# Embedding and attention of a transformer block: when weights, bias and mask tiles are requested

### Which function is being tuned?

```python
basis = gram_schmidt(U) @ gram_schmidt(V).T               # 32 columns each, one after the other
x = x + strength * (((x @ basis) @ basis.T[:, :R]) @ resp_w.T + resp_b + safety_bias)
x = rotate_in_fours(x, theta, phi)
scale, shift = split(silu(sin_emb(step)) @ W_ada + b_ada)
x = layernorm(x) * (1 + scale) + shift
q, k, v = x @ Wq + bq, x @ Wk + bk, x @ Wv + bv           # 16 heads of 32
scores = q @ k.T / sqrt(32) + attention_bias              # bias: 2 x 16 x 2048 x 2048, f32
probs = softmax(where(mask, -inf, scores))                # mask: 2 x 1 x 2048 x 2048
x = x + (probs @ v) @ Wo + bo
# then a gated feed-forward and an expert feed-forward
```

### What was edited?

The Ada weight is requested once the sixth dot product is there and the raw query and key weights once the eighteenth is, behind the small tensors. Five of the eight unit tiles and the first mask tile now live from the start; the raw weights (units 0 and 1), the split output weight (units 2 and 3) and x_in (unit 4) are views of them. In passes 5, 6 and 8 of the embedding SyncE's queue requests the bias of units 0 and 1 with the first mask tile, of units 2 and 3, and of unit 4. In attention, the first requests are the first queries and all four heads' keys, and then the second tile's queries and mask and the bias of units 5 to 7.

```diff
+EARLY = 5
@@ constants, gpsimd
-                pool.dma_start(w_ada[:], i.W_ada.rearrange("(c p) n -> p c n", p=P)).then_inc(w_loaded, 16)
                 for dst, src in loads:
                     pool.dma_start(dst, src, allow_slow_non_contiguous=True).then_inc(small_loaded, 16)
+                pool.wait_ge(dots_ready, 6)
+                pool.dma_start(w_ada[:], i.W_ada.rearrange("(c p) n -> p c n", p=P)).then_inc(w_loaded, 16)
+                pool.wait_ge(dots_ready, 18)
                 for n, src in enumerate((i.Wq, i.Wk)):
                     load_weight(keep, pool, n, src)
@@ prepare
-        wo_part = [sb(f"wo_part{w}", [P, C, D], F32R) for w in range(2)]
+        wo_part = keep.wo_part
@@ prepare, sync
+                def load_early(u):
+                    rows = ((u % HG) * S + (u // HG) * P)
+                    sp.dma_start(keep.unit[u][:], i.bias.rearrange("b h q s -> (b h q) s")[rows:rows + P, :]).then_inc(keep.bias_loaded[u], 16)
+
                 for g in range(NG + 1):
+                    if g == 5:
+                        sp.wait_ge(w_low, 4)
+                        load_early(0)
+                        load_early(1)
+                        sp.dma_start(keep.mask0[:], scr.mask[0:P, :]).then_inc(keep.mask0_loaded, 16)
+                    if g == 6:
+                        sp.wait_ge(wo_stored, 32)
+                        load_early(2)
+                        load_early(3)
+                    if g == NG:
+                        load_early(4)
                     for j in range(NQK):
@@ attend
-        mask = [sb(f"mask{t}", [P, S], BF16) for t in range(2)]
-        unit = [sb(f"unit{u}", [P, S]) for u in range(NU)]
+        mask = [keep.mask0, sb("mask1", [P, S], BF16)]
+        unit = keep.unit + [sb(f"unit{u}", [P, S]) for u in range(EARLY, NU)]
...
-        bias_loaded = [k.sem(f"at_bias_loaded{u}") for u in range(NU)]
+        bias_loaded = keep.bias_loaded
-        m_loaded = [k.sem(f"at_m_loaded{t}") for t in range(2)]
+        m_loaded = [keep.mask0_loaded, k.sem("at_m_loaded1")]
@@ attend, sync
-                for r in range(2):
-                    load_q(sp, 0, r, r)
-                    load_mask(sp, 0, r, r)
-                    for h in range(HG):
-                        if r == 0:
-                            load_k(sp, 0, h, 0)
-                        load_bias(sp, 0, r, h)
+                load_q(sp, 0, 0, 0)
+                for h in range(HG):
+                    load_k(sp, 0, h, 0)
+                load_q(sp, 0, 1, 1)
+                load_mask(sp, 0, 1, 1)
+                for u in range(EARLY, NU):
+                    load_bias(sp, 0, u // HG, u % HG)
@@ program
+        span = outer.enter_context(ExitStack())
+        keep.unit = [k.sb(span, f"unit{u}", [P, S]) for u in range(EARLY)]
+        keep.mask0 = k.sb(span, "mask0", [P, S], BF16)
...
+        as_rows = lambda u: keep.unit[u][:].rearrange("p (c n) -> p c n", c=C)
...
-            keep.x_in, keep.x_loaded = sb("x_in", [P, GT, D]), nc.alloc_semaphore(name="x_in_loaded")
-            keep.w_raw = [sb(f"wqkvo_raw{n}", [P, C, D]) for n in range(2)]
+            keep.x_in, keep.x_loaded = as_rows(4), nc.alloc_semaphore(name="x_in_loaded")
+            keep.w_raw = [as_rows(n) for n in range(2)]
+            keep.wo_part = [as_rows(2 + w).bitcast(F32R) for w in range(2)]
```

More of the change, by code:

```diff
@@ L1812, in program @@
         keep.eps5 = k.sb(outer, "eps5", [P, 1])
+        span = outer.enter_context(ExitStack())
+        keep.unit = [k.sb(span, f"unit{u}", [P, S]) for u in range(EARLY)]
+        keep.mask0 = k.sb(span, "mask0", [P, S], BF16)
+        keep.bias_loaded = [nc.alloc_semaphore(name=f"bias_loaded{u}") for u in range(2 * HG)]
+        keep.mask0_loaded = nc.alloc_semaphore(name="mask0_loaded")
+        as_rows = lambda u: keep.unit[u][:].rearrange("p (c n) -> p c n", c=C)
         with ExitStack() as front:
@@ L1832, in program @@
         k.pass_done()
+        span.close()
         with ExitStack() as back:
```

### What did one profiled run look like?

How to read it: one execution, slowest core, us unless ns; L and a number is a source line. 1 busy time by engine, 2 the same in 40 slices (tenths; PEclk the granted TensorE clock), 3 DMA queues, 4 the chain that set the end, 5 groups by cost and what they waited for, 6 DMA issues and landing times. The chain is left out here.

```text
span 4303.7 us, 100470 instructions
## 1 busy us (share of the span) xinstructions
PE 4114.9 (96%) x36439; PEld 3298.8 (77%) x36439; DVE 2893.3 (67%) x5862; ACT 2166.5 (50%) x3119; POOL 2503.5 (58%) x997
## 2 busy tenths in 40 slices
PE   6799979999999999999999998889999999999997
PEld 3477758888888888888888887767777787787876
DVE  6465559999989989999899996734444443344333
ACT  5322248888878888888888885311111111111111
POOL 1332259999999999999999996500000053136312
PEclk8799979999999999999999999989999999999999
DMA  8444389999999999999999986921100021012100
GB/s 291 171 167 152 142 287 348 326 346 333 331 317 336 326 343 337 347 332 335 323 348 338 337 317 211 307 61 38 50 29 29 30 79 64 30 54 88 56 30 30
DMA packets 320838, 905.33 MB, mean 210 GB/s; under 512 B 40016, under 2 KB 146528, under 8 KB 251056
## 3 DMA queue, kind: packets, MB, share of 16 engines
q1 hardware_dynamic: 309584, 867.45, 59.0%
q0 software_dynamic: 11104, 36.02, 2.7%
HBM read 792.18 MB, written 111.16 MB: 210 GB/s over the span
## 5 line engine op out<-in xcount | busy, mean ns | idle before, releaser
L940 POOL TENSOR_TENSOR unit<-unit,mask 128x1920 f32<-128x1920 f32 x512 | 1962.1, 3877 | 156.5 <-DMA unit<-in_bias 82.5
L1096 DVE CUSTOM_DVE_ANT_0 unit<-score_ps,unit 128x1024 f32<-128x1024 f32 x1024 | 1247.4, 1218 | 143.2 <-PE score_ps L961 84.4
L1037 ACT ACTIVATE unit<-unit,neg_max 128x2048 f32<-128x2048 f32 x512 | 1027.8, 2007 | 19.3 <-DVE neg_max L1111 19.3
L976 PE MATMUL turn_ps<-eye,unit 128*128 128x128 f32 x8192 | 999.8, 276 | 0.9 <-ACT unit L1037 0.6
L976 PEld LDWEIGHTS turn_ps<-eye,unit 128*128 128x128 f32 x8192 | 915.1, 142 | 104.3 <-DVE probs_t L1118 29.1
L1044 ACT COPY probs_t<-turn_ps 128x512 f32<-128x512 f32 x1280 | 720.0, 584 | 352.9 <-PE turn_ps L976 352.9
L1607 PE MATMUL ff_fp<-ff_ht,w 128*128 128x512 f32 x3072 | 764.6, 397 | 20.3 <-DVE ff_ht L1714 12.9
L1619 PE MATMUL ff_acc<-w,ff_hid 128*128 128x512 f32 x3072 | 758.4, 396 | 1.2 <-DVE ff_hid L1725 1.2
L1607 PEld LDWEIGHTS ff_fp<-ff_ht,w 128*128 128x128 f32 x3072 | 574.5, 188 | 164.1 <-DVE ff_ht L1714 13.3
L1619 PEld LDWEIGHTS ff_acc<-w,ff_hid 128*128 128x128 f32 x3072 | 576.9, 188 | 141.7 <-issue 1.6
L961 PE MATMUL score_ps<-k_stack,q_stack 128*128 128x512 f32 x2048 | 622.0, 425 | 43.6 <-DVE part_max L1096 27.5
(11 more groups left out here) (216 smaller groups left out, 3205.4 us busy)
## 6 DMA issues: line engine op xcount, KB each, us to landing
unit<-in_bias SPq DMA_DIRECT2D x512, 1024.0 KB, 9.9
mask<-mask_dram SPq DMA_DIRECT2D x128, 512.0 KB, 8.0
q_stack<-q_dram SPq DMA_DIRECT2D x512, 64.0 KB, 5.5
k_stack<-k_dram SPq DMA_DIRECT2D x128, 256.0 KB, 7.9
mask_dram<-mask_bf SPq DMA_DIRECT2D x32, 512.0 KB, 3.9
q_dram<-qk_parts SPq DMA_DIRECT2D x32, 512.0 KB, 3.1
k_dram<-qk_parts SPq DMA_DIRECT2D x32, 512.0 KB, 2.8
ff_res<-x_dram SPq DMA_DIRECT2D x16, 1024.0 KB, 5.7
```

Of the source, the lines that this page charges most:

```text
L940: nc.gpsimd.tensor_tensor(unit[u][:, 0:POOLED], unit[u][:, 0:POOLED], mask[r % 2][:, 0:POOLED], ALU.add).then_inc(unit_masked, 1)
L976: last = nc.tensor.transpose(at[:, kk * P:(kk + 1) * P], src[:, keys], keep.eye[:])
L1037: nc.scalar.activation(unit[u][:], unit[u][:], ACT.Exp, bias=neg_max[:, u:u + 1], accum_out=total[:, t, h:h + 1]).then_inc(exp_done, 1)
L1096: nc.vector.tensor_tensor_reduce(out=unit[u][:, cols], in0=score_ps[half][:], in1=unit[u][:, cols], scale=1.0, scalar=LOWEST, op0=ALU.add, ...
```

### How long did it take before?

| what | before |
|---|---|
| time, median of 3 | 4293.38 us |
| profiled execution: its own time | 4305.39 us |
| profiled execution: span | 4303.7 us |
| mean granted TensorE clock | 0.975 |
| TensorE (PE) busy | 4114.9 us, 96% |
| VectorE (DVE) busy | 2893.3 us, 67% |
| GpSimd (POOL) busy | 2503.5 us, 58% |
| ScalarE (ACT) busy | 2166.5 us, 50% |
| L940, mask added to a unit | x512, 3877 ns each, 1962.1 us |
| its idle time before | 156.5 us, of it 82.5 for the bias |

### What was expected?

GpSimd's mask addition, starved for bias, was taken to pace attention's opening, with GpSimd and transfers at their limit later. Sum: 4293.4 - 18 (opening) - 3 (weight requests) + 2 (embedding) = 4274.4 us; predicted 4274, range 4263 to 4286.

### What happened to the run time?

About level: a run takes 0.32% less time than it did.

| what | before | after |
|---|---|---|
| time, median of 20 runs each | 4293.7 us (4284.49 to 4308.74) | 4283.08 us (4271.96 to 4294.26) |
| ratio of the runs | | 0.9968, 95% interval 0.9958 to 0.9978 |
| profiled execution, its time and span | 4305.39, 4303.7 us | 4294.26, 4292.6 us |

By the ratio the kernel is faster by 0.32%, which on 4293.7 us is 13.7 us (9.4 to 18.0 by the interval). The two medians lie 10.6 us apart, inside that interval. Forecast were 19 us, to 4274.

What follows compares the result with a forecast made beforehand.

Steps and rivals of the forecast that it cites:

- What bounds the opening: Opening of attention: GpSimd's mask addition paces but starves for bias; 27 us by GpSimd alone, but some 8 MB still come.
- The price of the opening: Opening of attention: about 5.8 MB taken out, 16.6 us at 347 GB/s, taken as a gain of 18 us.
- The weight requests: First stage: later requests break up the first jam of mask loads, the same 4 MB comes later; gain 3 us.
- The cost in the embedding: Embedding: bursts of 2.6 and 2.1 MB ahead of query and key stores, mostly hidden by two store buffers; cost 2 us.
- That the gain lasts: Behind the opening: the gain should persist, since GpSimd and the transfers run at their limit and their work is unchanged.

### Why the forecast had the way right and the size too large

The main cause of the measured 13.7 us: before, attention opened with a queue of transfers that lands one piece after another, and 5.8 MB of it (the bias of five units, one mask tile) now land during the embedding. From attention's first request to the ninth unit's mask addition it takes 42.8 us instead of 58.0, 15.2 us less.

The parts were also run by themselves, each beside the unchanged kernel:

- With the early loads and the new order of requests, but the weight requests left where they were, it takes 43.2 us; the ratio of the times is 0.9950 (0.9933 to 0.9968).
- With only two bias tiles and the mask tile early it takes 50.3 us.
- With the new order of requests but nothing loaded early it takes 57.5 us, and the ratio is 0.9989 (0.9975 to 1.0003).
- With the moved weight requests alone it takes 57.6 us, at 0.9995 (0.9981 to 1.0008).

Point by point:

- **What bounds the opening.** The forecast said that GpSimd starves for bias there and that bytes taken out are what counts, with only part of the 27 us of its idle time to be had because keys, the second tiles and values still come. That held, though it put at 8 MB what still comes, and 12.0 MB are moved by the ninth unit's start (42.8 us at 281 GB/s): GpSimd masks four units at once and then waits 10.29 us for the second mask tile, which stands in the queue behind 4 MB of keys.
- **The price of the opening: 18 us forecast, 15.2 measured.** Here a term was mis-sized. The bytes were priced at 347 GB/s, the mean of a stretch in the middle of attention, at 16.6 us, and raised to 18 in view of GpSimd's 27 us. That mean was taken for the transfers' limit, but it mixes shapes. A bias tile (1 MB over 128 partitions) lands every 2.45 to 2.5 us, about 428 GB/s. A key strip (256 KB over 32 partitions) takes 1.2 us, 218 GB/s, while the transfer share shows 1.03 in both. In the stretch of the mean, 650 to 700 us before the change, pieces of the queries of 64 KB landed 0.7 us apart (at 690.3, 691.1 and 691.7), about 91 GB/s. What was moved was the fast kind: five bias tiles of 2.45 and a mask tile of 1.22, together 13.5 us. The landing of the ninth unit's mask tile shows 13.9 for it: 6.4 for two bias tiles and the mask tile, 7.5 for the other three bias tiles. The remaining 1.3 came from the new order, which the forecast had not priced. What stayed was the slow kind: the keys alone fill 568.3 to 586.3.
- **The weight requests: 3 us forecast, none seen.** This step failed. It said that the first stage gains when the weights are asked for later, because that breaks up the jam of mask loads at its start although the same 4 MB comes later. ScalarE's mask casts wait 33.9 us for those loads after, 33.2 before, and in the other three kernels with moved weight requests 35.5 to 42.6, against 32.6 and 32.7 in the other two without. The casts do run up to 11 us ahead early, but the Ada weight brings a wait of 6.13 us and the query and key weights one of 6.69, and the last cast starts at 129.0 us against 128.5. In windows of 50 us the first stage moves its data at a share of 0.78 to 0.89 throughout; that a request of 2 MB therefore costs about the same wherever it is put is an estimate from these waits (33.9 us in sum against 33.2) and was not tested by itself. The time of the kernel with these requests alone (0.9981 to 1.0008) does not exclude 3 us; the marks show no sign of them.
- **The cost in the embedding: 2 us forecast, none seen.** The bursts stand ahead of stores, but TensorE is busy for the whole 50 us of each window with them in it. From GpSimd's first weight cast to attention's first request it took 421.7, 422.0 and 423.2 us in the three kernels that load five bias tiles early, and 422.5, 423.4 and 423.6 in the three that load none. That the gain and the cost, forecast at 3 and 2 us and neither of them seen, nearly cancel in the sum is luck.
- **That the gain lasts.** The time kept 13.7 us (9.4 to 18.0) of the opening's 15.2, so no loss is shown behind it. A single trace could not have said so. Behind the opening GpSimd is 96% busy (1529 of 1600 us from 800 to 2400 us, before the change) at a transfer share of 0.99, and the passage through attention differs from trace to trace: the kernel with only the weight requests moved was 2.6 us behind at the ninth unit and 15.8 us ahead at the last one in its trace, though its ratio is 0.9995.

By the traces the ninth unit starts 14.8 us earlier, 15.2 for the opening minus 0.4 for a later first request, against 18 + 3 - 2 = 19 in the forecast.

What sets the rate of the slow kind is not shown by these runs. They show the rates: 218 GB/s for key strips, 237 with a head's strips in the order 0, 2, 1, 3, about 428 for bias tiles over 128 partitions, and 291 for the value transfers, over all 128 partitions too but in rows of 512 bytes. So the partitions are not all that counts.

### What carries over to other kernels?

- A stage that opens behind a barrier with a full queue is shortened by the landing time of what is moved out of that queue, at the rate of just those transfers (here 13.5 us by that sum and 13.9 measured, where the mean rate gave 16.6). Take it from consecutive landings of the same shape and not from the mean GB/s of a busy stretch; a share of 1.0 says nothing of the rate (1.03 here at 218 and at 428 GB/s).
- Changing the order within such a queue moves the first result (here by 14.5 us) and hardly the end of the queue (1.3 us). Asking later for the weights in a stage that moves data all along (share 0.78 to 0.89) only moved the waits (33.9 us in sum, 33.2 before).
- Judge a gain of a few tenths of a per cent by marks near the change (first request, ninth unit) and by the ratio of many runs, since single traces here scatter by more than the gain further on (20.7 us from the ninth unit to the last, against 13.7).

### What did the runs show of the hardware?

- Key strips, 256 KB into 32 partitions each, ran at half the rate of bias tiles, 1 MB over 128 partitions (218 against about 428 GB/s), at the same transfer share of 1.03. With a head's strips in the order 0, 2, 1, 3 it was 237 GB/s, at a share of 1.01.
- A size of 256 KB did not by itself mean 218 GB/s: value transfers of that size over 128 partitions, in rows of 512 bytes, landed every 0.90 us (291 GB/s).
- The time of the unchanged kernel spread from 4284.49 to 4308.74 us in 20 runs. Among the seven traces, the way from the ninth unit to the last took 1989.1 to 2009.8 us, a spread of 20.7, though the loop is the same in all; from the last unit to the end of the program the spread was 6.6 us (1673.5 to 1680.1). The 1989.1 are those of the kernel with a head's key strips in the order 0, 2, 1, 3, the 2009.8 those of the kernel before. From 800 to 2400 us, before the change, GpSimd is 96% busy at a transfer share of 0.99.
